# Graph attention: mask bias moved to ScalarE, one score buffer fewer, masks first in VectorE's order

## The diff under test

- The score matrix M is scaled by 2^-90 when it is split into high and low parts, so that the scores come out of TensorE scaled by it.
- The bias is made by ScalarE: Relu(1 - 2^126 * adj), 1 where adj is 0, otherwise 0. It goes into four buffers instead of two. VectorE's mask now computes (scores - bias) * 2^90.
- `pm` has eight buffers instead of nine, so the mask of chunk 7 of every second tile waits for chunk 7 of the tile before.
- VectorE's step was: low part of a turned chunk, transpose of chunk s-8, row sums, rows added, mask, row maximum, bias. It is now: transpose of chunk s-8, mask, row maximum, low part of the turned chunk, row sums, rows added.

```diff
-                    copy(M[:, :, HI, :], mP).then_inc(m_hi, 1)
+                    nc.scalar.activation(M[:, :, HI, :], mP, ACT.Copy, scale=SMALL).then_inc(m_hi, 1)
...
-        pm = sb("pm", [P, NC + 1, CH], F32)
-        bias = sb("bias", [P, 2, CH], BF16)
+        pm = sb("pm", [P, NC, CH], F32)
+        bias = sb("bias", [P, 4, CH], BF16)
...
-            return NC if a == 2 * NC - 1 else a % NC
+            return a % NC
...
                     nc.scalar.activation(turned[:, HI, :], turnP[:, :], ACT.Copy).then_inc(turned_hi, 1)
+                if live(k, s, -1):
+                    mask_bias(k, s, 1)
...
+            def mask_bias(k, s, ahead):
+
+                t, a = BODY * k + s + ahead, (s + ahead) % BODY
+                if not is_static(k) or t >= 4:
+                    act.wait_ge(masked, t - 3)
+                act.wait_ge(adj_ready, t + 1)
+                nc.scalar.activation(bias[:, a % 4, :], adj[:, a, :], ACT.Relu, bias=one[:, :], scale=-STEEP)\
+                    .then_inc(bias_ready, 1)
...
-            def turning(k, s):
+            def turned_low(k, s):
                 if of_pe(s, 9) and live(k, s, 9):
                     dve.wait_ge(turned_hi, nth_turn(k, s, 9) + 1)
                     low(turned[:, LO, :], turnP[:, :], turned[:, HI, :].bitcast(F32)).then_inc(turned_lo, 1)
+
+            def turning(k, s):
                 if not of_pe(s, DMA_FLIP) and live(k, s, DMA_FLIP):
...
             def step(k, s):
                 turning(k, s)
+                if live(k, s, 0):
+                    t, u, c = BODY * k + s, s // NC, s % NC
+                    dve.wait_ge(scores_done, t + 1)
+                    dve.wait_ge(bias_ready, t + 1)
+                    if not is_static(k) or t >= NC:
+                        if of_pe(s, NC):
+                            dve.wait_ge(turn_done, nth_turn(k, s, NC) + 1)
+                        else:
+                            dve.wait_ge(flipped, nth_bounce(k, s, NC) + 1)
+                    if not is_static(k) or t >= 1:
+                        dve.wait_ge(masked, t)
+                    nc.vector.memset(tick[:, :], 0.0)
+                    nc.vector.tensor_tensor_reduce(out=pm[:, slot(s), :], in0=scoreP[s % 4][:, :], in1=bias[:, s % 4, :],
+                                                   scale=1.0 / SMALL, scalar=-2.0 * BIG, op0=ALU.subtract, op1=ALU.max,
+                                                   accum_out=mx[:, u, c:c + 1]).then_inc(masked, 1)
+                    if c == NC - 1:
...
+                turned_low(k, s)
                 if s % NC == 0 and of_tile(k, s, 2):
                     row_sums(2 * k + s // NC - 2, s // NC)
                 if s % NC == 7 and of_tile(k, s, 2):
...
-                if live(k, s, -1):
-                    mask_bias(k, s, 1)
```

More of the change, by code:

```diff
@@ L38 @@
 BIG = 1e30
+SMALL = 2.0 ** -90
+STEEP = 2.0 ** 126
 def is_static(v):
@@ L465, in stream @@
                     dve.wait_ge(m_hi, 1)
-                    low(M[:, :, LO, :], mP, M[:, :, HI, :]).then_inc(m_lo, 1)
+                    nc.vector.scalar_tensor_tensor(out=M[:, :, LO, :], in0=mP, scalar=SMALL,
+                                                   in1=M[:, :, HI, :].bitcast(F32), op0=ALU.mult,
+                                                   op1=ALU.subtract).then_inc(m_lo, 1)
             def sums(layer, e, f):
@@ L785, in attention @@
         veps, rstd = sb("veps_att", [P, 2, 1], F32), sb("rstd_att", [P, 2, 1], F32)
+        one = sb("one", [P, 1], F32)
         scoreP = [ps(f"scoreP{i}") for i in range(4)]
@@ L796, in attention @@
         q_done, q_hi, q_lo = sem("q_done"), sem("q_hi"), sem("q_lo")
-        adj_ready, bias_ready = sem("adj_ready"), sem("bias_ready")
+        one_ready, adj_ready, bias_ready = sem("one_ready"), sem("adj_ready"), sem("bias_ready")
         scores_done, masked, mrow_ready, nmax_ready = (sem(n) for n in
@@ L1094, in late @@
                     late_high(i)
+            act.wait_ge(one_ready, 1)
+            mask_bias(0, 0, 0)
             walk(act, step)
@@ L1132, in step @@
                 turning(k, s)
+                if live(k, s, 0):
[14 more added lines that the diff above has]
+                    if c == NC - 1:
+                        m = 2 * k + u
+                        dve.wait_ge(masked, t + 1)
+                        nc.vector.reduce_max(mrow[:, u, :], mx[:, u, :], AX.X).then_inc(mrow_ready, 1)
+                        dve.wait_ge(mrow_ready, m + 1)
+                        nc.vector.tensor_scalar_mul(nmax[:, u, :], mrow[:, u, :], -1.0).then_inc(nmax_ready, 1)
+                turned_low(k, s)
                 if s % NC == 0 and of_tile(k, s, 2):
@@ L1139, in step @@
                     add_rows(n, r)
[L1140 to L1156, removed]
-                        m = 2 * k + u
-                        dve.wait_ge(masked, t + 1)
-                        nc.vector.reduce_max(mrow[:, u, :], mx[:, u, :], AX.X).then_inc(mrow_ready, 1)
-                        dve.wait_ge(mrow_ready, m + 1)
-                        nc.vector.tensor_scalar_mul(nmax[:, u, :], mrow[:, u, :], -1.0).then_inc(nmax_ready, 1)
-                if live(k, s, -1):
-                    mask_bias(k, s, 1)
                 if s == 12 and (not is_static(k) or k + 1 < NT // 2):
@@ L1249, in late @@
                 scaled(NT - 1, 1)
-            mask_bias(0, 0, 0)
+            nc.vector.memset(one[:, :], 1.0).then_inc(one_ready, 1)
             walk(dve, step)
```

## The computation

```python
def _L1_gnn_ref(x, S, W, U):
    S = S + jnp.eye(n, dtype=S.dtype)
    h = x @ W
    scores = h @ U @ h.T
    mask = S > 0
    scores = jnp.where(mask, scores, -jnp.inf)
    att = jax.nn.softmax(scores, axis=-1)
    att = att * mask.astype(att.dtype)
    S_tilde = S * att
    return S_tilde @ h
x = _layernorm(x + _L0_gnn_ref(x, adj, L0_gnn_W1, L0_gnn_W2), axis=-1)
x = _layernorm(x + _L1_gnn_ref(x, adj, L1_gnn_W, L1_gnn_U), axis=-1)
```

## Where the time went without the edit

| | before |
|---|---|
| time, median of 3 runs | 1658.88 us (1658.59 to 1660.43) |
| the profiled execution's own time | 1659.66 us |
| its span in the trace | 1657.8 us |
| TensorE busy | 1624.9 us, 98% |
| VectorE busy | 1099.7 us, 66% |
| ScalarE busy | 732.6 us, 44% |
| GpSimd busy | 586.5 us, 35% |
| VectorE, mask bias (L1117) | 256 of 740 ns, 189.5 us |
| VectorE, mask and maximum (L1153) | 256 of 687 ns, 175.9 us |
| ScalarE, exponential (L1054) | 256 of 713 ns, 182.3 us |

### Profiler output for the unedited kernel

One profiled execution on the slowest core, in us unless ns is written; L12 is line 12 of the kernel. 1 busy time (PEld: TensorE's weight loads), 2 busy tenths in 40 slices (PEclk: granted clock), 3 DMA queues, 4 the chain that ended last, 5 costly groups with the idle time before them and its releaser, 6 DMA issues. The chain is left out here.

```text
span 1657.8 us, 28491 instructions
## 1 busy us (share of the span) xinstructions
PE 1624.9 (98%) x8164; PEld 1360.0 (82%) x8164; DVE 1099.7 (66%) x2483; ACT 732.6 (44%) x1439; POOL 586.5 (35%) x510
## 2 busy tenths in 40 slices
PE   8999999999999999999999999999999999999997
PEld 6888888888888888888878888888888888888876
DVE  5555454554566656665576787887887777887775
ACT  5554444454444444444324344344344344344343
POOL 0000000000000000000037677677777777777773
PEclk9999999999999999999999999999999999999999
DMA  7655555555556665666856666656666656666651
GB/s 291 221 198 188 186 191 179 189 202 189 206 188 222 206 212 179 219 219 212 297 205 198 206 197 198 211 191 198 206 196 200 213 190 199 211 191 199 205 183 53
DMA packets 195520, 333.33 MB, mean 201 GB/s; under 512 B 21520, under 2 KB 117264, under 8 KB 194576
## 3 DMA queue, kind: packets, MB, share of 16 engines
q1 hardware_dynamic: 188704, 317.02, 58.0%
q10 hardware_dynamic: 6768, 15.73, 2.5%
HBM read 272.11 MB, written 60.56 MB: 201 GB/s over the span
## 5 line engine op out<-in xcount | busy, mean ns | idle before, releaser
L436 DVE TENSOR_TENSOR adj_parts<-adj_raw,adj_parts 128x512 fp32r<-128x512 f32 x512 | 349.7, 691 | 315.4 <-ACT adj_parts L297 314.7
L297 ACT ACTIVATE adj_parts<-adj_raw 128x512 fp32r<-128x512 f32 x512 | 320.7, 631 | 392.8 <-PE aggP L574 389.5
L968 POOL TENSOR_TENSOR pm<-pm,adj 128x512 f32<-128x512 f32 x252 | 336.7, 1349 | 89.5 <-ACT pm L1054 80.1
L285 POOL TENSOR_TENSOR rstd<-veps,neg_half 128x1 f32<-128x1 f32 x32 | 18.0, 562 | 816.4 <-DVE veps L524 816.4
L973 POOL TENSOR_TENSOR flip_parts<-flip_raw,flip_parts 128x512 fp32r<-128x512 f32 x155 | 206.7, 1333 | 133.0 <-ACT flip_parts L1060 131.3
L1153 DVE CUSTOM_DVE_ANT_0 pm<-scoreP,bias 128x512 f32<-128x512 f32 x256 | 175.9, 687 | 100.3 <-PE scoreP L1261 92.2
L1054 ACT ACTIVATE pm<-pm,nmax 128x512 f32<-128x512 f32 x256 | 182.3, 713 | 110.5 <-DVE nmax L1162 110.5
L1276 PE MATMUL accP<-node_x,flip_parts 128*128 128x512 f32 x620 | 230.6, 406 | 0.0
L572 PE MATMUL aggP<-adj_parts,node_x 128*128 128x512 f32 x512 | 201.4, 393 | 7.7 <-DVE adj_parts L436 7.7
L1259 PE MATMUL scoreP<-node_h,q 128*128 128x512 f32 x512 | 204.5, 399 | 1.7 <-PEq L69 1.7
L572 PE MATMUL aggP<-adj_parts,node_h 128*128 128x512 f32 x512 | 202.2, 395 | 0.0
(11 more groups left out here) (180 smaller groups left out, 2654.3 us busy)
## 6 DMA issues: line engine op xcount, KB each, us to landing
adj_raw<-adjT SPq DMA_DIRECT2D x256, 512.0 KB, 3.4
adj<-adjN SPq DMA_DIRECT2D x128, 512.0 KB, 3.6
zd<-adj SPq DMA_DIRECT2D x155, 256.0 KB, 2.2
flip_raw<-zd SPq DMA_DIRECT2D x620, 64.0 KB, 2.1
x1T<-src_parts ACTq DMA_DIRECT2D x7, 1024.0 KB, 8.6
node_h<-x1T SPq DMA_DIRECT2D x14, 512.0 KB, 6.3
src_raw<-xT SPq DMA_DIRECT2D x8, 512.0 KB, 4.7
h1T<-outT ACTq DMA_DIRECT2D x8, 512.0 KB, 3.3
```

The costliest lines, as they stand in the source:

```text
L297: return nc.scalar.activation(out, value, ACT.Copy)
L436: return nc.vector.tensor_tensor(out, value, high.bitcast(F32), ALU.subtract)
L968: return nc.gpsimd.tensor_tensor(pm[:, slot(a), :], pm[:, slot(a), :], adj[:, a, :], ALU.mult)
```

## On the chip

Slower: a run takes 5.5% more time than it did.

| | before | after |
|---|---|---|
| time, median | 1659.17 us (1658.59 to 1660.43, 4 runs) | 1750.02 us (1749.65 to 1750.30, 4 runs) |
| ratio, 95% interval | | 1.0546 [1.0528, 1.0565] |
| the profiled execution's span | 1657.8 us | 1747.8 us |
| TensorE busy | 1624.9 us | 1648.0 us |
| TensorE not busy (span less busy) | 32.9 us | 99.8 us |

The kernel is slower by 91 us. First its page: busy time by engine, and then the groups of instructions that the change touches (busy us, mean ns of one | idle before, and what ended it).

What follows compares the result with a forecast made beforehand. TensorE was taken as the attention's limit (197.6 of 200 us busy). Added waits of 2.4 us a tile, less 0.15 for GpSimd's weights, gave 2.25 over 31 tiles: 70 us more, so 1727 us, range 1692 to 1750.

Steps and rivals of the forecast that it cites:

- The mask sits behind the transposes: Attention, VectorE: mask of chunk c+8 still waits for TensorE's transposes of chunk c; if not, about 1650 us (chance of faster 0.07).
- Chunk 6: Attention, low part of chunk 6: TensorE resumes 1.4 us later; q product covers all but 0.4 every second tile; mean 0.9.
- Chunk 0: Attention, low part of chunk 0: done at about 1308.0, so TensorE, without a wait before, waits 1.3 us.
- Chunk 3: Attention, low part of chunk 3: the same sum as for chunk 0 leaves a TensorE wait of about 0.2 us.
- The maximum is known sooner: Attention, row maximum: known some 1.7 us sooner, removing TensorE's short waits for GpSimd's weights, 0.15 us a tile.
- ScalarE has room for the bias: Attention: the bias (0.42 to 1.1 us) leaves VectorE and becomes an Exp-sized pass that ScalarE has room for.

## Looking back

### Why the prediction of slower was right, and what its sum left out

The forecast was 1727 us, 70 us more than before, with a range up to 1750; measured were 1750.02 us, 91 more, at the edge of that range. Direction and mechanism were right; the size came out 21 us too small, for reasons that the sum had left out.

**The main cause.** TensorE itself transposes three chunks (512 columns each) of every tile, numbers 0, 3 and 6, and needs each of them as a high and a low part. In the changed kernel VectorE makes the low part only after masking one chunk, transposing another, masking a second one and, for chunk 6, taking the row maximum. This work starts only when TensorE's transposes end, because the mask that stands first overwrites the buffer that they read. TensorE reaches the product that needs the low part sooner than VectorE does. Its waits for low parts grew from 11.3 to 83.2 us. With VectorE's old order put back, and every other part of the change kept, the kernel took 1649.03 us and the waits were 4.8 us. With VectorE's order changed and nothing else, it took 1795.61 us. With the whole change kept and only TensorE's product of such a chunk moved one step later, it took 1655.85 us. The first two show that the order is the cause, the third that it acts through this one deadline. With the low part moved ahead of the mask, but still behind the transpose, the kernel took 1670.69 us: of the 101 us, about 79 are the price of the mask and the maximum ahead of the low part, 22 that of the transpose.

**The mask sits behind the transposes: right.** The forecast hung on this: it would have failed if a VectorE with less work had run ahead of them. It did not. In the changed kernel VectorE was idle for 3.23 us ahead of such a mask and began it 0.05 us after the transposes ended. VectorE has 164 us less work, and waits longer for the same releaser. The lost ninth buffer isn't the cause. Before, chunk 7 of every tile (and not only of every second) wrote into a buffer last used two tiles earlier; now it takes the one of the tile before. With eight buffers kept and VectorE's old order put back, the kernel took 1649.03 us, 10 us less than before.

**Chunk 6: right in one tile of two, too small in the other.** TensorE was forecast to resume 1.4 us later than before, that is after 0.33 + 1.4 = 1.73 us of idle time; the trace has 1.74. In every second tile TensorE still has 12 short products for the score operand of a later tile (the q product) to do meanwhile. There 0.4 us was forecast, and 0.79 measured (TensorE and VectorE of the changed kernel):

```profile
1293.35 0.60 PE L1311 MATMUL turn_att<-ident,pm 128*128 128x128 f32 x4
...
1294.18 0.06 DVE L1155 MEMSET tick_att<- 128x1 f32 x1 [3.42 <-PE turn_att L1311]
1294.22 0.69 DVE L1156 CUSTOM_DVE_ANT_0 pm<-scoreP,bias 128x512 f32<-128x512 f32 x1
...
1294.84 0.71 DVE L1138 STREAM_TRANSPOSE adj<-pm 128x512 f32<-128x512 f32 x1
...
1295.82 0.69 DVE L1156 CUSTOM_DVE_ANT_0 pm<-scoreP,bias 128x512 f32<-128x512 f32 x1
...
1297.56 0.50 PE L1285 MATMUL accP<-node_x,turned 128*128 128x512 f32 x1 [0.79 <-DVE turned L1121]
```

The mask begins 0.27 us after the transposes end and the second mask 0.27 us after VectorE's transpose, instead of 0.05 and 0.04 in the other tile. The forecast had taken one tile's rows for both. Why the two differ is open. Here the profile names the transposes as the releaser itself.

**Chunk 0: a little too large.** A wait of 1.3 us was forecast; the trace has 0.98 to 1.09. Each part is there (mask, row sums, moments, transpose, mask), and the low part ends 3.70 us after the transposes instead of the forecast 3.87.

**Chunk 3: right.** 0.2 us was forecast. The profile books no wait, but the first product starts 0.34 us after the last score product instead of 0.23, and the second 0.34 us after the first instead of 0.24, 0.21 us in all (TensorE of the changed kernel):

```profile
1314.94 0.39 PE L1270 MATMUL scoreP<-node_h,q 128*128 128x512 f32 x1
1315.28 0.50 PE L1285 MATMUL accP<-node_x,turned 128*128 128x512 f32 x1
1315.62 0.28 PE L1287 MATMUL accP<-node_x,turned 128*128 128x256 f32 x1
```

**The maximum is known sooner: right.** 1.7 us was forecast. Counted from the end of chunk 6's transposes, the negated maximum was done after 4.18 us before (1321.71 to 1325.89) and after 2.48 us now (1321.58 to 1324.06). TensorE's waits for GpSimd's weights (4.9 us) are gone from the list, as forecast.

**The step that was mis-sized: what a wait costs.** The sum took idle time that the profile books for lost time. TensorE's time outside busy grew by 66.9 us (32.9 to 99.8), close to the forecast 70. In part that is luck: over 31 tiles chunk 6 was forecast some 6 us too small and chunk 0 some 8 us too large, by the rows above. The other 23.1 us of the span are growth of TensorE's *busy* time (1624.9 to 1648.0). Of the forecast only chunk 3's 0.2 us a tile, 6 us in all, lie there; for the rest the sum had no term. Two more things are seen in them. The first is the restart:

```profile
1304.64 0.39 PE L1269 MATMUL scoreP<-node_h,q 128*128 128x512 f32 x1
1304.86 0.39 PE L1270 MATMUL scoreP<-node_h,q 128*128 128x512 f32 x1
...
1306.24 0.50 PE L1285 MATMUL accP<-node_x,turned 128*128 128x512 f32 x1 [0.98 <-DVE turned L1121]
1306.57 0.28 PE L1287 MATMUL accP<-node_x,turned 128*128 128x256 f32 x1
```

Products start 0.23 us apart when nothing holds them, so the next was due at 1305.09 and came 1.15 us late, though 0.98 is booked, because the last product's own 0.39 us count as busy; and the one after it follows 0.33 us later instead of 0.24. A wait booked at 0.98 cost about 1.25 us, 0.27 more. With 48 more waits (69 against 21) that is an estimated 13 us. Two runs compared give less: with the low part between the transpose and the mask TensorE has 42 more booked waits than with the old order (50 against 8), its clock is 1.000 in both, and its busy time is 5.1 us longer (1626.5 against 1621.4), 0.12 us for each. Part of the difference is that the old order has short waits too, which are not booked.

The second is the clock. TensorE sat idle for 2.21 us, up to 937.71, and towards the end of this time the granted clock fell (columns: stretch, length, busy and count of PE, PEld, DVE, ACT, POOL, clock, DMA, GB/s):

```profile
936.00:938.00 2.00, 0.29 (x1) 0.30 (x2) 1.93 (x6) 0.91 (x3) 1.64 (x3) 0.89 0.87 295
938.00:940.00 2.00, 2.00 (x7) 1.71 (x7) 0.53 (x2) 1.49 (x4) 1.70 (x2) 0.50 0.61 180
...
942.00:944.00 2.00, 2.00 (x13) 1.69 (x12) 0.00 (x0) 0.00 (x0) 0.00 (x0) 1.00 0.86 256
```

0.50 is the 1.2 GHz level of the two, and 7 products start there in 2 us instead of 13. Apart from the last microseconds of the span, the clock fell like this six times in the changed kernel and once in the kernel before. The span's mean of 0.994 against 0.999 is an estimated 9 us of full-speed time (0.006 of 1747.8 less 0.001 of 1657.8).

Restarts (6 to 13 us by the two prices), the clock (9) and the shifts of chunk 3 (31 times 0.21, some 6) make 21 to 28 us for the 23.1 measured. They are estimates, and no run isolated one of them. The kernel with VectorE's order changed alone shows the same sign: a clock of 0.984 and 46 us more than the changed kernel, of which only 25 are booked as waits.

**ScalarE has room for the bias: right.** Its Relu takes 0.71 us, and VectorE waited for it only three times, all at the start of the attention (5.0 us in total). With VectorE's old order put back and the bias left on ScalarE the kernel is 10 us faster than before. Only one table load of 1.3 us shows in the whole changed kernel, at its start, although Exp, Copy and Relu alternate. That agrees with the Trainium skill, "ScalarE: Activation LUTs", section "Table sets: the hidden batching unit", by which relu and copy come with every table set.

### What to carry to other kernels

When the order of one engine's work is changed, ask of each result who needs it next and how much slack it has, and don't judge by the engine's load. A lighter engine doesn't run ahead if its first piece of work waits for another engine: all that is put between that release and an urgent result is paid nearly one for one (the low part of chunk 6 began 1.40 us later, and TensorE's idle time before its product grew by 1.41 us). Here the urgent result was TensorE's operand, and part of the work put ahead of it (the maximum, which was known 1.7 us sooner and gave back 4.9 us in all) had slack. Count a wait of a nearly saturated TensorE at more than its booked idle time, by an estimated 0.1 to 0.3 us more for each in these kernels, and look at the granted clock behind the long ones.

### What the runs showed of the hardware

- In the kernel before, the bias on VectorE took 0.42 to 0.43 us in each of the 102 cases (of 256) in which GpSimd was not running, and 0.42 to 1.53 us, with a median of 1.08, in the 123 in which GpSimd ran all or nearly all of the time. For example, the one at 1315.87 took 1.11 us, and GpSimd was multiplying from 1315.40 to 1318.13. Its mean was 740 ns; ScalarE's took 705 to 725 ns throughout. So VectorE is the faster engine for it when it is undisturbed, and in this kernel it wasn't. GpSimd's product went from 1349 to 1298 ns when the bias left VectorE. Both agree with the Trainium skill, "Perfetto Trace Analysis", section "Optimizing Scalar/DVE Operations", which says that GpSimd and VectorE share a read port of SBUF, and that a VectorE operation that uses two ports holds it as an exclusive lock. Whether the bias used two ports, no run here shows.
- The length of a single wait didn't decide whether the clock fell. In the changed kernel TensorE waited for a low part 19 times for 1.74 us or longer, and behind six of these waits the clock fell. It fell to 0.50 behind a wait of 1.74 us up to 994.00; behind one of 1.74 us up to 1324.72, and behind the longest of all, 3.61 us up to 1714.20, it stayed at 1.00:

```profile
996.00:998.00 2.00, 2.00 (x8) 1.71 (x7) 0.00 (x0) 0.12 (x2) 1.28 (x1) 0.50 0.63 125
...
1310.00:1330.00 20.00, 18.26 (x95) 14.85 (x95) 8.49 (x27) 10.74 (x25) 11.78 (x10) 1.00 0.67 202
...
1700.00:1720.00 20.00, 14.66 (x77) 11.73 (x75) 9.65 (x31) 9.49 (x21) 9.99 (x9) 1.00 0.31 97
```
